# A graph layer with routed experts: adjacency load issued one tile further ahead, root behind the third gather, two ScalarE copies behind the next sign

### What does this kernel compute?

```python
def gnn(X, A):                       # X = layernorm(x), 8192 x 256; A: 8192 x 8192, int32, sparse
    Ab = A > 0
    keep = Ab & (cumsum(Ab, axis=1) <= 64)
    cnt = keep.sum(axis=1)
    nb_mean = keep @ X / max(cnt, 1)
    xj = leaky_relu(nb_mean @ W_nb.T + b_nb)
    xi = leaky_relu(X @ W_line.T + b_line)
    return xi + where(cnt > 0, xj, 0)

def ffn(xf):                         # 64 experts, 8 per token, 512 slots each, hidden 512
    probs = softmax(xf @ gate_w.T + bias); topw, topi = top_k(probs, 8)
    ...                              # tokens into slots, silu(buf @ w1) * (buf @ w3) @ w2, added back by weight
    return routed + silu(xf @ ws1) * (xf @ ws3) @ ws2

x = x + gnn(layernorm(x))
x = x + ffn(layernorm(x))
```

### What was edited?

SyncE issues the adjacency load of tile i+3 at the head of step i, where it issued that of tile i+2; the load of tile 2 goes ahead of the loop. GpSimd computes the root of the second layernorm behind the third of the eight gathers, where it was behind the fourth. ScalarE copies h_t and ranks of a tile behind the sign, exp and tanh of the next step, where it copied them just ahead of that sign.

```diff
@@ SyncE
             x_load(Tile(0, 0))
+            adj_load(Tile(0, 2))
 
             def step(i, valid):
-                if valid(-2):
-                    adj_load(i.back(-2))
+                if valid(-3):
+                    adj_load(i.back(-3))
                 if valid(-1):
                     x_load(i.back(-1))
@@ GpSimd
                     for k in range(NBR):
                         gather(near[:, i.slot(2), k, :], idx[i.slot(2)][:, k:k + 1], near_in[i.slot(2)][k])
-                        if k == 3 and valid(2):
+                        if k == 2 and valid(2):
                             second_root(i.back(2))
@@ ScalarE
                     act.activation(tanh_sb[:, :], ps_h1[:, :], ACT.Tanh, scale=0.5).then_inc(tanh_done, 1)
+                if valid(4):
+                    t = i.back(4)
+                    act.wait_ge(ht_done, t.n + 1)
+                    if t.at_least(1):
+                        act.wait_ge(y_done, t.n)
+                    act.activation(h_t[:, :, :], ps_tr, ACT.Copy).then_inc(ht_copied, 1)
+
+                    act.wait_ge(ranks_done, t.n + 1)
+                    if t.at_least(4):
+                        act.wait_ge(ranks_out[t.slot(4)], 16 * t.round(4))
+                    act.activation(ranks_sb[:, t.slot(4), :], ps_ranks, ACT.Copy).then_inc(ranks_copied, 1)
                 if valid(1):
                     t = i.back(1)
                     act.wait_ge(sums_done, t.n + 1)
@@
                     act.activation(xf_t[:, :, :], ps_xf, ACT.Copy).then_inc(xft_copied, 1)
-                if valid(3):
-                    t = i.back(3)
-                    act.wait_ge(ht_done, t.n + 1)
-                    if t.at_least(1):
-                        act.wait_ge(y_done, t.n)
-                    act.activation(h_t[:, :, :], ps_tr, ACT.Copy).then_inc(ht_copied, 1)
-
-                    act.wait_ge(ranks_done, t.n + 1)
-                    if t.at_least(4):
-                        act.wait_ge(ranks_out[t.slot(4)], 16 * t.round(4))
-                    act.activation(ranks_sb[:, t.slot(4), :], ps_ranks, ACT.Copy).then_inc(ranks_copied, 1)
```

### What did one profiled run look like?

How to read it: one execution, slowest core, us unless ns; L and a number is a source line. 1 busy time by engine, 2 the same in 40 slices (tenths; PEclk the granted TensorE clock), 3 DMA queues, 4 the chain that set the end, 5 groups by cost and what they waited for, 6 DMA issues and landing times.

```text
span 2498.9 us, 39058 instructions
## 1 busy us (share of the span) xinstructions
PE 2115.9 (85%) x11841; PEld 1705.2 (68%) x11841; DVE 1795.1 (72%) x3458; ACT 1508.7 (60%) x1989; POOL 1338.1 (54%) x1195
## 2 busy tenths in 40 slices
PE   0289839988489478899969999999999999999997
PEld 0256626665366355666647888888888888888886
DVE  5588868878588768888836666666676666666663
ACT  5667738776478467777725555555555555555553
POOL 0355535554445355555523666665655656566664
PEclk9989969989689788998988999999999999999998
DMA  8858838777377557787534666666666666666663
GB/s 346 358 225 320 323 120 316 306 304 300 113 294 308 200 213 307 293 313 307 207 100 140 154 159 155 161 154 145 161 149 158 153 151 158 142 162 152 160 152 35
DMA packets 211901, 523.22 MB, mean 209 GB/s; under 512 B 53159, under 2 KB 154984, under 8 KB 201437
## 3 DMA queue, kind: packets, MB, share of 16 engines
q1 hardware_dynamic: 134412, 428.08, 45.4%
q0 software_dynamic: 77184, 92.56, 20.0%
q10 hardware_dynamic: 80, 0.02, 0.0%
HBM read 510.74 MB, written 63.06 MB: 230 GB/s over the span
## 4 chain that ended last, share of the span: by engine, by line
PE 53%; DVE 21%; issue 11%; POOL 9%; DMA 3%; ACT 2%; POOLq 1%; DVEq 1%; SPq 0%; ACTq 0%
DVE idx L889 16%; PE bank L1296 15%; PE bank L1298 14%; PE bank L1297 14%; POOL near L519 7%; PE bank L1331 2%; PE bank L1242 2%; PE bank L1224 2%; POOL rstd L533 1%; DVE idx_more L918 1%; DVE sign_sb L911 1%; DMA near<-xn_d,idx 1%; PE bank L1252 1%; DMA sign_sb<-in_x 1%; ACT sign_sb L648 1%
## 5 line engine op out<-in xcount | busy, mean ns | idle before, releaser
L519 POOL DMA_INDIRECT near<-xn_d,idx x512 | 526.7, 1029 | 551.2 <-DVE idx L889 271.4
L889 DVE FIND_INDEX8 idx<-ones,sign_sb 128x8 uint32<-128x8200 bf16 x64 | 556.4, 8693 | 0.0
L648 ACT ACTIVATE sign_sb<-adj_sb,minus_half 128x8192 bf16<-128x8192 int32 x64 | 455.4, 7116 | 98.3 <-DVEq L938 87.5
L593 POOL DMA_INDIRECT gathered<-rows_d,slot_ids x256 | 285.6, 1116 | 392.4 <-DVE slot_ids L1091 284.3
L613 POOL DMA_INDIRECT out<-y_sb,add_ids x256 | 432.4, 1689 | 107.4 <-issue 86.1
L729 ACT ACTIVATE silu<-bank 128x512 f32<-128x512 f32 x256 | 151.8, 593 | 453.6 <-PE bank L1298 453.6
L1296 PE MATMUL bank<-slots_high,w_high 128*128 128x512 f32 x1024 | 407.6, 398 | 11.7 <-issue 8.5
L1298 PE MATMUL bank<-slots_high,w_low 128*128 128x512 f32 x1024 | 401.2, 392 | 0.0
L1297 PE MATMUL bank<-slots_low,w_high 128*128 128x512 f32 x1024 | 401.0, 392 | 0.0
L1110 DVE TENSOR_TENSOR eh_sb<-silu,bank 128x512 f32<-128x512 f32 x256 | 175.4, 685 | 269.7 <-ACT silu L729 269.7
L1242 PE MATMUL bank<-mean_diag,near 128*128 128x128 f32 x2048 | 255.8, 285 | 131.4 <-POOLq L563 108.1
(11 more groups left out here) (141 smaller groups left out, 3513.1 us busy)
## 6 DMA issues: line engine op xcount, KB each, us to landing
adj_sb<-in_adj SPq DMA_DIRECT2D x64, 4096.0 KB
w_sb<-in_w SPq DMA_DIRECT2D x192, 512.0 KB, 4.1
rows_d<-row SPq DMA_DIRECT2D x64, 160.0 KB, 1.9
sign_sb<-in_x SPq DMA_DIRECT2D x8, 1024.0 KB, 8.0
xn_d<-adj_sb SPq DMA_DIRECT2D x8, 1024.0 KB, 7.9
x_sb<-in_x SPq DMA_DIRECT2D x64, 128.0 KB
xn_sb<-xn_d SPq DMA_DIRECT2D x64, 128.0 KB
near<-xn_d,idx POOLq DMA_INDIRECT x512, 2.5
```

The source lines that it names most:

```text
L519: pool.indirect_dma_start(out=out_ap, out_offset=None, in_=xn_d, in_offset=bass.IndirectOffsetOnAxis(idx_ap, 0), bounds_check=T - 1, oob_i ...
L593: pool.indirect_dma_start(out=gathered[s][:, q, :], out_offset=None, in_=rows_d, in_offset=bass.IndirectOffsetOnAxis(slot_ids[t.slot(4)][: ...
L648: act.activation(sign_sb[:, i.slot(2), 0:T], adj_sb[:, i.slot(2), :], ACT.Sign, bias=minus_half[:, :], scale=1.0, accum_out=sign_sum[:, i. ...
L889: dve.max_index(idx[s][:, :], ones8[:, :], sign_sb[:, s, :]).then_inc(idx_ready, 1)
```

### How long did it take before?

| | us |
|---|---|
| time, median of 3 runs (2503.15 to 2514.04) | 2508.97 |
| profiled execution, its time | 2500.61 |
| profiled execution, its span | 2498.9 |
| VectorE busy | 1795.1 (72%) |
| ScalarE busy | 1508.7 (60%) |
| GpSimd busy | 1338.1 (54%) |
| TensorE busy | 2115.9 (85%) |
| two searches in a row started at | 704.15 and 720.35 |

### What did the forecast say?

It took a ring through VectorE and GpSimd to bound the 64 tile steps of the first half. 56 steps at 0.8 us, 45 us, off 2509 gave about 2464 us, 2440 to 2497 in 8 of 10 cases.

### Faster or slower?

New time over old: 1.0297, so slower.

The changed kernel takes 2581.7 us (median of 4 runs, 2577.25 to 2590.02) beside 2509.65 for the kernel before (4 runs): ratio 1.0297, 95% interval 1.0275 to 1.0318. It is 72 us slower. The profiled execution took 2577.25 us with a span of 2575.6. Nearly all of the loss lies in the tile steps: from the first search to the last the changed kernel takes 1229.7 us where the kernel before took 1160.9, 69 of the 77 us between the two profiled spans. What follows the last search, the experts' half above all, took 1268 and 1261 us.

A forecast was written before the change was run, and what follows sets the result against it.

The forecast's parts named there:

- Step that failed: the load: Adjacency load behind the ranks store but one tile further ahead: more time to land, DMA close to full but not over.
- more time to land: The adjacency load, issued one tile further ahead behind the ranks store, was to have more time to arrive.
- the DMA share: Share of DMA in the tile steps, 0.87 before, was to grow to some 0.93, close to full but not over.
- Strongest way to the other side: Tile steps: late h_t lengthens the ring through y, loads queue behind ranks store; 0.4 us more per step, 2531 us; slower 0.06.
- The root: GpSimd's root one gather earlier brings VectorE's shift and search at least 1.03 us earlier in 56 steps, 58 us at most.
- a quarter off: Taken off the gain because TensorE and ScalarE bind some steps, above all where the clock is low; leaves 45 us.
- y 0.7 us later: TensorE gets y about 0.7 us later as h_t ends near 731.0, in a step busy 36.91 of 40 us.
- TensorE's clock: Some steps were to be bound by TensorE and ScalarE instead, above all where the clock is low.

### Why was the prediction wrong?

**Main cause.** The change lets the 4 MB adjacency load go out in the middle of the eight gathers of a tile, and the gathers behind it land only some 10 to 14 us after the load was sent, up to 5 us after TensorE comes for them. The sums, the product y that stands behind them on TensorE, the base add that waits for y and the next search follow from there. It is shown by one line: with only the copy of ranks put back ahead of the sign, all else of the change kept, the kernel took 2485.1 us, not 2581.7. That copy releases a store on SyncE, and the load stands behind that store in SyncE's order. It is the load and not the store that costs: with ranks and h_t left late and only the load held until the eight gathers had landed, the kernel took 2497.55 us.

In the kernel before, the load stood behind the eighth gather of the tile before:

```profile
704.15 8.69 DVE L889 FIND_INDEX8 idx<-ones,sign_sb 128x8 uint32<-128x8200 bf16 x1
...
707.87 1.00 POOL L519 DMA_INDIRECT near<-xn_d,idx  x1 [0.30 <-issue]
...
709.14 0.35 SPq L383 DMA_DIRECT2D adj_sb<-in_adj  x1
```

How the moment of the load sets the time, by runs that differ in it (us from the start of a search to the load, the median step of each trace, where a step's gathers are those of the indices that this search finds; in a step of the changed kernel TensorE comes for these gathers at 22 to 24):

| kernel | load sent | where | time, us |
|---|---|---|---|
| before | 5.1 | behind the gathers of the tile before, ahead of all eight | 2509.65 |
| changed, ranks alone back | 10.9 | behind the first or second gather | 2485.1 |
| changed, both copies back (one run) | 11.9 | behind the second gather, mostly | 2494.73 |
| changed | 14.1 | behind the third gather | 2581.7 |
| changed, load held by an early signal of GpSimd | 16.7 | behind the fifth gather | 2624.02 |
| changed, load held until the gathers had landed | 23.7 | behind all eight | 2497.55 |

Neither early nor late is bad in itself: the load costs time where it stands ahead of a gather that is needed sooner than some 14 us behind it. A load at 11 us holds up most of the gathers (9.2 us in the median of those whose landing the trace shows) and harms little, since they are needed at 22 to 24; at 14 it holds up five, and those too long.

**Step that failed: the load.** The prediction looked at the load's own deadline ("more time to land") and at the DMA share, which it saw rise from 0.87 to 0.93. The share fell to 0.68 in the same stretch, 760 to 800 us. It didn't ask what the load would stand in front of: it had named the shift of the load behind the ranks store, and in its sum the load stands at nothing. Measured, the load went out 14.1 us into the step instead of 5.1, the mean step without an extra pass grew from 16.67 to 17.43 us, and the three with one by 23 us together.

**Strongest way to the other side: right sign, wrong mechanism for the most part.** The prediction's way to a slower kernel was h_t copied behind sign, exp and tanh, with the loads behind the ranks store as a second cause, 0.4 us a step and 2531 us in all. TensorE waits for h_t 5.9 us in the whole run, and with the load cut to a quarter and h_t still late the steps took 14.9 us. With h_t late and ranks early the kernel took 2485.1 us beside 2504.73 for the kernel before. The half sentence on the load was the real one, but it gave no price of its own and did not name the gathers.

**The root: mechanism right, size off.** One gather fewer ahead of the root was to give up to 58 us, 56 steps at 1.03, and 45 us with a quarter off. With the root's move alone the wait for rstd, which GpSimd makes from the root, did go, from 73.7 us to 8.5, and the median step from 16.2 to 15.5 us, but the kernel gained only 0.57%, about 14 us. In the trace of that run, an execution of 2501.73 us, VectorE's wait for y grew from 72.4 to 103.0 us and its wait for the exp of ScalarE from 25.4 to 51.8 us: most of what the shift no longer waited for was waited for elsewhere. With shorter steps the load also overtook the eighth gather in 5 of 58 steps, and TensorE's wait for that one cost 5.68 us in one of them. How the missing 31 us divide among these was not settled.

**y 0.7 us later.** The prediction had y start about 0.7 us later, as it needs h_t. In a step of the changed kernel h_t was ready at 745.17 and the sums that stand ahead of y ended at about 752, so the later h_t cost nothing there.

**TensorE's clock** is low behind the late gathers. After a wait for one the last 24 matmuls of the sums took 5.49 us, 229 ns each, where all 32 took 3.74 us, 117 ns each, in a step of the kernel before: about the lower and the higher of the clock's two levels, 1.2 and 2.4 GHz. The granted clock in 740 to 760 us, where TensorE waited for gathers between its matmuls, is 0.83 of full speed and in 760 to 780 it is 1.00. The sums were busy 302.1 us in all, 255.8 before; but the product of xf_t (line L1224) was busy 259.0, 297.9 before, and TensorE as a whole 2116.8 and 2115.9. So the run as a whole shows no loss to the clock; what it costs on the path of the late steps was not separated.

On the shared engines: the Trainium skill, "DMA: Bandwidth & Descriptors", section "Issuing engines are not separate DMA queues", says that transfers run on the same 16 DMA engines whichever engine started them. The traces agree: a load sent by SyncE took GpSimd's gathers from 2.8 to 9.4 us. The same page, section "Queues, rings and completion order", has each DMA engine take turns, a packet at a time, between the queues that have work. By that alone a small gather might be thought to slip in between the load's packets; the landing of the gathers here was signalled 9 to 12 us after they were sent, and for what waits on them the measurement decides. How the packets took turns on the way no trace here shows.

### What carries over to other kernels?

When a bulk load moves, look not only at its own deadline but at which small transfers are sent behind it and when their reader comes for them; reckon with the load's whole length as their delay (9 to 12 us here, behind a load of 4 MB). A copy that releases a store moves everything that stands behind that store in the issuing engine's order, so a move on one engine can shift a transfer by several us. A wait that vanishes from the profile, here that for rstd, is no gain until the waits that grew have been looked up.

### What did the runs show of the hardware?

A signal that GpSimd gave by a nop, placed behind eight indirect gathers, came at least three gathers early: SyncE, waiting for it, sent its load at 760.62, and the sixth gather began at 761.08. Waiting for the landing of the eighth gather put the load behind all eight. And a load sent at the same place in nearly every step, behind the third gather, gave alternating steps through long stretches, 14.8 and some 20 us, with a mean of 17.4 that few single steps show.
